# Self-attention: another order of the units, and other latencies in the plan of TensorE's order

## The edit

The units of chunk 0 of all four head groups come first, then chunks 3, 2 and 1. Before, one unit of chunk 0 came first and three came last. In the simulation of `weave`, an exponential starts no sooner than 300 ns and the product's columns after TensorE gets to it, where it was 60 ns after its end; its fixed part is 70 ns in place of 200; its bank pair is free 150 ns after it in place of 60; an unmasked exponential counts as done after 200 ns in place of 100. A ring item's reading on VectorE starts no sooner than 300 ns and its columns after TensorE gets to it, and a maximum product takes 0.3 ns a column of TensorE in place of 0.35.

```diff
--- before.py
+++ after.py
@@ -434,7 +434,7 @@
 
 def chunk_order():
 
-    return [(0, 0)] + [(g, qc) for qc in (3, 2, 1) for g in range(NG)] + [(1, 0), (2, 0), (3, 0)]
+    return [(g, qc) for qc in (0, 3, 2, 1) for g in range(NG)]
 
 
 class Plan:
@@ -526,11 +526,11 @@
                 k, pair = score // 2, score % 2
                 ci, kb, off = self.steps[k]
                 self.order.append(("score", k, pair))
+                done = value_end.get(k - self.SLOTS, 0.0)
+                act = max(act, pe + 300 + 0.46 * (CH - off), done) + 70 + 1.667 * (CH - off)
                 pe += 20 + (CH - off) * 0.46
-                done = value_end.get(k - self.SLOTS, 0.0)
-                act = max(act, pe + 60, done) + 200 + 1.667 * (CH - off)
-                pair_free[pair] = act + 60
-                masked = 900 if kb >= BPC * self.chunks[ci][1] else 100
+                pair_free[pair] = act + 150
+                masked = 900 if kb >= BPC * self.chunks[ci][1] else 200
                 exp_end[k, pair] = act + masked
                 score += 1
             elif kind == "value":
@@ -551,8 +551,9 @@
                 else:
                     maxima.pop(0)
                 self.order.append(head)
-                pe += 20 + 0.35 * self.tiles[head[1]][3] if head[0] == "max" else 150 if head[0] == "rows" else 450
-                dve = max(dve, pe + 60) + ring_cost(head)
+                wide = self.tiles[head[1]][3] if head[0] == "max" else P
+                dve = max(dve, pe + 300 + 0.46 * wide) + ring_cost(head)
+                pe += 20 + 0.3 * wide if head[0] == "max" else 150 if head[0] == "rows" else 450
                 bank_free[ring_n % self.RING] = dve + 60
                 ring_n += 1
                 if head[0] == "rows":
```

## The computation

```python
q, k, v = jnp.split(jnp.einsum('btc,fc->btf', x, w_qkv), 3, axis=-1)   # 16 heads of 16
att = jnp.einsum('bhqd,bhkd->bhqk', q, k) * D ** (-0.5)
att = jnp.where(causal, att, -inf)
att = jax.nn.softmax(att, axis=-1)
out = jnp.einsum('bhqk,bhkd->bhqd', att, v)
```

## The kernel as it stood

| | before |
|---|---|
| median of 3 runs | 1213.73 us |
| profiled execution, its own time | 1218.63 us |
| its span | 1216.8 us |
| granted TensorE clock, mean | 0.915 |
| TensorE / VectorE / ScalarE / GpSimd busy in the span | 89% / 64% / 55% / 21% |
| first maximum product to last scaling of the self-attention | 77.2 to 525.7 us |

### Profiler output for the unedited kernel

The page is one execution under the profiler, slowest core; times in us unless marked ns, Lnnn a source line. Parts: engine busy times, 40 slices in busy tenths (PEclk is TensorE's granted clock), DMA queues, the critical chain, the costliest instruction groups (busy, mean ns, idle before and its releaser), DMA issues. The chain is left out here.

```text
span 1216.8 us, 18378 instructions
## 1 busy us (share of the span) xinstructions
PE 1084.0 (89%) x6617; PEld 630.9 (52%) x6617; DVE 783.6 (64%) x1814; ACT 674.7 (55%) x828; POOL 261.3 (21%) x297
## 2 busy tenths in 40 slices
PE   6889999999999999864799999797549999999997
PEld 4654443444444344354699999695433344343443
DVE  5669898888888888259555565475953344344443
ACT  4641476667766677643233333223137888878884
POOL 0001010011111111344400000215503443444443
PEclk9876699999999999887799999896559999999998
DMA  3000000000000000041100000004455455546542
GB/s 106 1 9 1 1 1 1 2 2 2 2 1 2 1 3 2 2 137 57 46 0 0 0 0 0 11 1 114 99 128 124 105 115 126 125 104 147 113 105 69
DMA packets 24619, 56.71 MB, mean 47 GB/s; under 512 B 4990, under 2 KB 15870, under 8 KB 20350
## 3 DMA queue, kind: packets, MB, share of 16 engines
q1 hardware_dynamic: 24544, 55.74, 18.7%
HBM read 46.02 MB, written 3.15 MB: 40 GB/s over the span
## 5 line engine op out<-in xcount | busy, mean ns | idle before, releaser
L713 ACT ACTIVATE att_prob<-att_banks 128x1024 f32<-128x1024 f32 (+3 forms) x320 | 270.5, 897 | 166.7 <-PE att_banks L671 165.5
L1667 ACT ACTIVATE ffn_hid<-ffn_banks 128x1024 f32<-128x1024 f32 x256 | 243.0, 1028 | 52.0 <-PE ffn_banks L1620 52.0
L735 DVE TENSOR_REDUCE att_pmax<-att_banks 128x1 f32<-128x512 f32 x384 | 242.3, 683 | 26.8 <-PE att_banks L649 25.7
L649 PE MATMUL att_banks<-keep_kst,keep_qst 62*128 62x512 f32 (+3 forms) x640 | 219.3, 482 | 10.9 <-DVE att_pmax L739 3.6
L649 PEld LDWEIGHTS att_banks<-keep_kst,keep_qst 62*128 62x128 f32 x640 | 102.2, 198 | 178.6 <-DVE att_pmax L735 106.5
L1681 DVE SCALAR_TENSOR_TENSOR keep_v<-ffn_banks,keep_b,keep_attn 128x512 f32<-128x512 f32 x128 | 96.1, 751 | 147.6 <-PE ffn_banks L1628 128.1
L1611 POOL TENSOR_TENSOR keep_v<-keep_v 128x512 f32<-128x512 f32 x96 | 123.4, 1286 | 211.7 <-DVE keep_v L1681 207.1
L1620 PE MATMUL ffn_banks<-keep_stack,keep_w 98*128 98x512 f32 x512 | 154.1, 424 | 9.9 <-ACT ffn_hid L1667 6.7
L685 PE MATMUL att_banks<-att_prob,keep_vh 128*32 128x512 f32 (+3 forms) x1280 | 153.9, 555 | 0.1
L671 PE MATMUL att_banks<-keep_qst,keep_kst 64*128 64x512 f32 (+3 forms) x640 | 148.0, 404 | 5.5 <-ACT att_prob L713 5.4
L640 POOL TENSOR_SCALAR_AFFINE_SELECT att_prob<-att_prob 128x256 f32<-128x256 f32 x128 | 51.3, 406 | 459.1 <-ACT att_prob L713 457.8
(11 more groups left out here) (225 smaller groups left out, 1566.8 us busy)
## 6 DMA issues: line engine op xcount, KB each, us to landing
keep_attn<-scratch_gates SPq DMA_DIRECT2D x128, 256.0 KB, 4.7
keep_stack<-route_th SPq DMA_DIRECT2D x32, 128.0 KB, 2.4
keep_attn<-in_x SPq DMA_DIRECT2D x4, 512.0 KB, 7.7
keep_x<-in_x SPq DMA_DIRECT2D x4, 512.0 KB, 7.6
keep_stack<-route_tl SPq DMA_DIRECT2D x16, 128.0 KB, 2.3
out<-keep_x SPq DMA_DIRECT2D x4, 512.0 KB, 6.3
keep_wf<-in_ctx SPq DMA_DIRECT2D x1, 1664.0 KB, 7.2
keep_wf<-in_ctxT SPq DMA_DIRECT2D x1, 1602.0 KB, 9.9
```

The costliest lines, as they stand in the source:

```text
L649: return pe.matmul(banks[:, bank, 0:width], qst[rows, at(query(g, h, qb * P), P)], kst[rows, at(key(g, h, c * CH), width)], start=True, st ...
L713: act.activation(prob[:, k % plan.SLOTS, heads, off:CH], banks[:, 2 * pair:2 * pair + 2, off:CH], ACT.Exp, scale=SCALE).then_inc(exp_done, 1)
L735: return dve.tensor_reduce(out, banks[:, bank, 0:width], AX.X, ALU.max)
L1667: act.activation(hid[:, first:first + len(own), :], banks[:, A + UB * (j % AS):A + UB * (j % AS) + len(own), :], ACT.Gelu).then_inc(gelu_d ...
```

## Forecast, written ahead of the run

No one engine alone was taken to limit self-attention. From 1213.7 us, 9 us off the tail and 2 us from the reordered middle gave 1203 us, with 1192 to 1215 us in 8 of 10 cases.

## Measured

The kernel now needs 1.7% more time.

The changed kernel takes 1232.02 us (median of 6 runs, 1230.27 to 1234.17); beside it the kernel before takes 1212.17 us. The ratio is 1.0166, with a 95% interval of 1.015 to 1.0183: slower, by 20 us.

The account below looks back on a forecast made before the run.

Parts of the forecast that it names:

- The stretch from the first to the last maximum: Self-attention, first to last maximum: 418 us conserved, as three small units only move their maxima from middle to start.
- The new latencies could give 2 us more, or lose as much: Middle of self-attention: reordering by the new latencies could use VectorE's idle tenth for 2 us, or lose as much.
- The tail was to be 21 us in place of 30.4: After the last maximum: the rest of chunk 1's last unit takes 21 us, not 30.4, so 9 us off.
- the unit before the last would be nearly through: End of self-attention: the last unit's maxima take about 19 us, so the unit before should be nearly done.
- The way to the slower side: Low clock at the start, scores falling behind maxima, most of two chunk-1 units left at the end: 1222 us; slower 0.10.

## Review

### Why the prediction was wrong

The prediction was 1203 us, faster; measured were 1232.0 us, slower by 1.66% (1.5% to 1.83%). The main cause is the new ring latency in the simulation that makes the static order. With the order of the units alone the kernel took 1215.8 us; with the three lines of the ring item's timing added to it, 1234.4 us; with the exponential's latencies added in their stead, 1220.9 us. (The ring is the three PSUM banks through which TensorE hands VectorE the maxima, the row turns and the output turns; "stretch" is the time from the first to the last maximum read, "tail" that from there to the last scaling.)

- *The stretch from the first to the last maximum was taken as conserved, at 418 us.* (The 418 us count from the first maximum product; from read to read it is 415.7.) That holds, within what one profile of each can tell, for the order of the units alone: 418.7 us, from 415.7. Three small units cost VectorE's stretch about as much at the start as they did near the end. It fails with the new latencies: 437.8 us. VectorE's own work hardly changed (0.681 us for a full maximum, both times; 2.5 us more busy time in the stretch); its idle time there went from 55.2 us with the new order of units to 71.8 us, and it was products of maxima that it waited for.
- *The new latencies could give 2 us more, or lose as much; the sum took the 2 us as a gain, for no reason that was given.* This is the step that failed most: a term of 2 us that measured some 16 to 19 us the other way, by 1232.0 us with all the new latencies, or 1234.4 with the ring's alone, beside 1215.8 with none. I had read the diff's constants and not the order that they make. In that order most steps of a chunk-3 unit (a group of heads with the last 512 queries, 16 steps) hold three maxima, where four are needed to keep up and where the old order mostly had four. In one such step three took 2.23 us, four had taken 2.70. The missing ones pile up around a late row turn, the turn of the finished maxima that the next unit's scores need, and there ScalarE stood idle for 6 us. It is the latency that shapes this order, and not the 0.3 ns a column in place of 0.35: with the ring's new latency alone and 0.35 kept, the plan still gives the first three units of chunk 3 three maxima in 8 of the 15 steps before the last, and piles of 11 to 15; with the old latency and 0.3, four or more in 11 of 15, and piles of at most 5. (These two orders were only printed, not run.) My reading, not tested: the simulation now charges 300 ns and the columns whenever VectorE meets an empty ring, and so lets a score pair or a value product go ahead of the fourth maximum.
- *The tail was to be 21 us in place of 30.4, for 9 us off.* For the order of the units alone the tail was 32.5 us, not 21. The failed step was that at the last maximum the unit before the last would be nearly through: at the last maximum (498.2 us) the unit two before the last had its output scaled only at 500.7 us, and the two last units took 17.1 and 12.6 us more. The scores lag the maxima by more than a unit in the middle of the kernel before as well, and its trace had it: in the timeline of VectorE, the row turn of the unit (0, 1) is copied and its output scaled 42.8 us later, while row turns of chunk 1 follow each other every 21 us.

```profile
405.28 0.27 DVE L762 CAST att_nrow<-att_banks 32x128 fp32r<-32x128 f32 x1
```

```profile
448.07 0.42 DVE L771 TENSOR_TENSOR keep_attn<-att_banks,att_rden 128x256 f32<-128x256 f32 x1
```

  So the backlog of three small units was replaced by one of two larger units, and nothing was won. The new latencies did shorten the tail, to 25.0 us with the whole change, by 7.5 us beside the order alone. That was paid for with 19 us of stretch.
- *The way to the slower side* was the low clock at the start, and scores that fall behind the maxima until most of two chunk-1 units are left at the end: 1222 us. The small units at the start left VectorE idle for 15.1 us in place of 5.7 with the order of the units alone, but the stretch grew by 3 us only. With the new latencies the scores fell back less at the end, by the shorter tail. So the slower side came, but not this way.

The low clock in the middle looked like the cause and was mostly not. With the whole change the mean granted clock of the five 50 us windows from 200 to 450 us is 0.90, 0.86, 0.90, 1.00 and 0.83, which makes 51 us at the 1.2 GHz level. They are five pieces, each of which begins within 3 us of a row turn with a pile of 10 maxima or more around it; the two row turns between that have no pile have no low clock either. With the maximum products of those piles made three times over, the clock was 1.00 in all of them, the stretch was 437.6 us in place of 437.8, and the time fell to 1228.9 us: 3 us by the medians, 7 by the ratios to the kernel before. With the piles mostly spread over the steps the low clock in these windows went down to 14 us, and the time stayed at 1231.9 us. The Trainium skill, "TensorE: Matmul & The Clock Gate", section "Terms", puts the penalty at the throttled time times the share of the clock that is taken away; for these 51 us that would be an estimate of 26 us. The run here gives less: 3 to 7 us came back, though the added products take some time of their own.

What stays open: which feature of the order costs how much. Restoring four maxima a step and the earlier row turn in five units took 3.5 us of VectorE's idle time out of the middle of the units and 3.8 out of their first steps, but added 4.5 to their ends, and the time stayed at 1231.9 us. The ring's timing is shown as the cause of the loss; that the three-maxima steps are a part of it is likely from the waits, but no run shows it by its time. Nor was any run made of that hunk's two terms apart. The ring's timing was added by itself only in the new order of the units, and the two parts of the change make each other worse: in the old order of units all the new latencies together cost 8 to 10 us, by ratios and by medians (1223.0 us beside 1212.9), in the new one 16 to 18 (1232.0 beside 1215.8). Why isn't known. Where the exponential's latencies lose their 5 us isn't settled either, beyond a tail of 34.9 us in place of 32.5.

### What to carry to other kernels

When a static order comes out of a simulation, print the order that a change of its constants makes and count: how many items of the limiting engine stand in each step, how many it needs, and where the rest piles up. A retuned latency need not make a better order; here it made a worse one, in a simulation whose other figures (a full maximum at 602 ns, where 681 ns are recorded) had stayed as they were. Before a unit is moved to the end to shorten a tail, measure how far the consumers lag the producers in the steady state: here it was 42.8 us, and swapping the last units only changed which work was left at the end.

### What the runs showed of the hardware

The clock was at one half for 51 of the 250 us from 200 to 450 us. It could be held at 1.00 there by 182 repeated products of up to 512 columns into banks that were about to be read, without lengthening the stretch (437.6 beside 437.8 us). That gave back 3 to 7 us of the whole time, far from half of the 51. VectorE's busy time in three of those windows was the same within 0.8 us at either clock (41.42 and 42.00 us, 42.12 and 41.87, 41.10 and 41.84), so TensorE's clock alone didn't set the pace there.
